# A fused group norm and attention kernel: chunks of the maximum, score tiles and denominators put in another order in the middle of each image's slot

### Which function is being tuned?

```python
xn = group_norm(x, gamma, beta)          # 8 groups, x is (8, 32, 32, 64)
xf = xn.reshape(B, N, C)                 # N = 1024, C = 64
q = xf @ wq + bq
k = xf @ wk + bk
v = xf @ wv + bv
attn = jnp.einsum('bnc,bmc->bnm', q, k) * scale
attn = jax.nn.softmax(attn, axis=-1)
out = jnp.einsum('bnm,bmc->bnc', attn, v)
out = out @ wp + bp
return (xf + out).reshape(B, H, W, C)
```

### Which lines change?

In slots 1 to 6 chunk 3 goes ahead of the wait for the sums and of the denominators; chunk 4 stands between tiles 4 and 5, chunk 5 between the values of tile 0 and tile 6, and chunk 6 between tile 7 and the values of tile 1. On VectorE the turning of the denominators goes from behind the maximum of chunk 5 to behind that of chunk 3. No instruction is added or taken away.

```diff
                 reduce_chunk(p, 2, wide)
                 reduce_chunk(p, 3, wide)
+                turn_denominators(b - 1, misc)
                 reduce_chunk(p, 4, wide)
                 if exists(s):
                     later_steps(s)
                 reduce_chunk(p, 5, wide)
-                turn_denominators(b - 1, misc)
                 reduce_chunk(p, 6, wide)
                 if exists(z):
                     copy_means(b)
@@
                 next_max_chunk(p, 2)
                 next_tile(b, 2)
                 next_tile(b, 3)
+                next_max_chunk(p, 3)
                 if b >= 2:
                     pe.wait_ge(y_done, b - 1)
                 else:
                     pe.wait_ge(var_eps_done, 4)
                 pe.wait_ge(sum_done, SUMS * b)
                 denominators(b - 1, prob_sum[(b - 1) % 2], misc)
-                next_max_chunk(p, 3)
                 next_tile(b, 4)
+                next_max_chunk(p, 4)
                 next_tile(b, 5)
-                next_max_chunk(p, 4)
                 weigh_values(b, 0)
+                next_max_chunk(p, 5)
                 next_tile(b, 6)
-                next_max_chunk(p, 5)
                 next_tile(b, 7)
+                next_max_chunk(p, 6)
                 weigh_values(b, 1)
                 weigh_values(b, 2)
                 if exists(z):
                     pe.wait_ge(sum_T_done, z)
                     pe.wait_ge(den_turned, b)
                     group_mean(z, misc[:, MEAN_COL])
-                next_max_chunk(p, 6)
                 if exists(s):
                     pe.wait_ge(xn_done, s)
                     pe.wait_ge(exp_done, T * b + T - 1)
```

### Where does the old version spend its time?

One profiled execution on the slowest core, in us unless ns is written; L12 is line 12 of the kernel. 1 busy time (PEld: TensorE's weight loads), 2 busy tenths in 40 slices (PEclk: granted clock), 3 DMA queues, 4 the chain that ended last, 5 costly groups with the idle time before them and its releaser, 6 DMA issues.

```text
span 184.9 us, 3211 instructions
## 1 busy us (share of the span) xinstructions
PE 174.3 (94%) x1208; PEld 91.7 (50%) x1208; DVE 135.2 (73%) x191; ACT 113.5 (61%) x180; POOL 143.1 (77%) x85
## 2 busy tenths in 40 slices
PE   7989979899898999999999999999999999999992
PEld 7857545434543565436634655356533654444432
DVE  3269776578688986897697778898688864719863
ACT  3478296694986379754987188717972574056500
POOL 4249659996899989998999989998999899970000
PEclk9999999999999999999999999999999999999998
DMA  6830000000000001000100010000100010001002
GB/s 117 280 142 4 0 0 0 2 5 2 0 0 4 2 8 51 4 0 2 57 4 2 2 60 0 0 2 20 40 0 1 4 57 0 2 5 57 0 31 82
DMA packets 3262, 4.84 MB, mean 26 GB/s; under 512 B 704, under 2 KB 1328, under 8 KB 3248
## 3 DMA queue, kind: packets, MB, share of 16 engines
q1 hardware_dynamic: 3248, 4.65, 7.8%
HBM read 2.49 MB, written 2.10 MB: 25 GB/s over the span
## 4 chain that ended last, share of the span: by engine, by line
PE 77%; DVE 13%; POOL 4%; ACT 3%; issue 1%; DVEq 0%; ACTq 0%; POOLq 0%
PE attn L858 28%; PE scores L803 24%; PE wide L781 11%; DVE chunk_max L587 11%; POOL prob_sum L296 4%; PE misc L875 4%; PE scores L881 4%; PE misc L866 2%; DVE keyed L573 1%; PE scores L760 1%; ACT probs L435 1%; DVE y_out L736 1%; ACT q_hi L370 1%; PE misc L747 1%; ACT keyed L393 0%
## 5 line engine op out<-in xcount | busy, mean ns | idle before, releaser
L296 POOL TENSOR_TENSOR prob_sum<-prob_sum,probs 128x1024 f32<-128x1024 f32 x42 | 99.9, 2378 | 4.2 <-ACT probs L435 0.2
L587 DVE TENSOR_REDUCE chunk_max<-wide 128x1 fp32r<-128x1024 f32 x60 | 73.1, 1218 | 28.2 <-PE wide L781 28.2
L435 ACT ACTIVATE probs<-scores 128x1024 f32<-128x1024 f32 x64 | 63.4, 1024 | 33.5 <-PE scores L803 33.0
L858 PE MATMUL attn<-probs,values 128*64 128x512 f32 x256 | 61.7, 603 | 0.0
L781 PE MATMUL wide<-k_hi,q_hi 64*128 64x512 f32 x120 | 28.6, 473 | 3.4 <-DVE chunk_max L587 3.1
L858 PEld LDWEIGHTS attn<-probs,values 128*64 128x64 f32 x256 | 15.8, 136 | 25.8 <-issue 23.3
L803 PE MATMUL scores<-q_hi,key_hi 64*128 64x512 f32 x128 | 26.7, 412 | 0.9 <-ACT probs L435 0.8
L803 PE MATMUL scores<-q_lo,key_hi 64*128 64x512 f32 x128 | 25.4, 390 | 0.0
L803 PE MATMUL scores<-q_hi,key_lo 64*128 64x512 f32 x128 | 25.4, 390 | 0.0
L781 PEld LDWEIGHTS wide<-k_hi,q_hi 64*128 64x128 f32 x120 | 11.2, 183 | 25.2 <-DVE chunk_max L587 17.8
L296 POOL TENSOR_TENSOR prob_sum<-probs 128x1024 f32<-128x1024 f32 x7 | 16.8, 2400 | 6.3 <-ACT probs L435 6.3
(11 more groups left out here) (117 smaller groups left out, 177.0 us busy)
## 6 DMA issues: line engine op xcount, KB each, us to landing
x_T<-in_x_turned_dram SPq DMA_DIRECT2D x8, 256.0 KB, 5.6
out_dram<-y_out SPq DMA_DIRECT2D x7, 256.0 KB, 2.0
out_dram<-y_out SPq DMA_DIRECT2D x2, 128.0 KB, 1.7
max_rows<-max_T SPq DMA_DIRECT2D x14, 4.0 KB
packed<-in_packed_dram SPq DMA_DIRECT2D x1, 192.0 KB, 3.9
packed<-in_packed_dram SPq DMA_DIRECT2D x1, 130.5 KB, 2.7
bp_all<-in_bp_dram SPq DMA_DIRECT2D x1, 32.0 KB, 3.9
beta_all<-in_beta_dram SPq DMA_DIRECT2D x1, 32.0 KB, 4.6
```

Source lines behind the costliest of these rows:

```text
L296: nc.gpsimd.tensor_tensor(prob_sum[b % 2][:, :], so_far[:, :], probs[i][:, :], ALU.add).then_inc(sum_done, 1)
L435: nc.scalar.activation(probs[i][:, :], scores[flip_of(b, i)][:, :], ACT.Exp, scale=SCALE).then_inc(exp_done, 1)
L587: nc.vector.reduce_max(chunk_max[:, p, j:j + 1], made_in[:, :], AX.X).then_inc(max_done, 1)
L858: product = nc.tensor.matmul(attn[x_half * C:(x_half + 1) * C, :], values[b][:, t * C:(t + 1) * C], probs[i][:, x_half * HALF:(x_half + 1) ...
```

### What were the times without the change?

| | before |
|---|---|
| median of the runs | 186.47 us |
| the profiled execution: its time, its span | 186.82 us, 184.9 us |
| TensorE (PE) busy | 174.3 us, 94% of the span |
| GpSimd (POOL) busy | 143.1 us, 77% |
| VectorE (DVE) busy | 135.2 us, 73% |
| ScalarE (ACT) busy | 113.5 us, 61% |
| the chain that ended last, by engine | PE 77%, DVE 13%, POOL 4%, ACT 3% |
| maxima of the chunks, DVE L587, 128x1024 | 60 times, mean 1218 ns |
| mean granted clock of TensorE | 0.997 |

### What was expected?

TensorE was taken as the bound, busy 19.77 of a slot's 20.00 us. About +0.65 us in each of slots 1 to 4 (2.6), +0.85 and +0.15 made 3.6 us, taking 186.5 to 190.1 us, range 189.0 to 191.4.

### Did it help?

New time over old: 1.0157, so slower.

| | before | after |
|---|---|---|
| median of the runs | 186.53 us (186.47 where quoted ahead) | 189.53 us |
| the profiled execution: its time, its span | 186.82, 184.9 us | 189.05, 187.2 us |
| PE busy | 174.3 us | 173.3 us |
| POOL busy | 143.1 us | 143.0 us |
| DVE busy | 135.2 us | 136.0 us |

The changed kernel is slower by 1.6%: the ratio is 1.0157, with a 95% interval of 1.0127 to 1.0186. Each median is of four runs and takes in one slow run (190.18 and 192.62 us), while the ratio is of the fast runs alone, whose medians are 186.47 and 189.05 us. The forecast was 190.1 us.

What follows compares the result with a forecast made beforehand.

Steps and rivals of the forecast that it cites:

- The mechanism: At chunk 6 on TensorE: reached at about 75.3 us, right behind tile 7, before the maximum of chunk 5 is ready.
- The size of the wait: TensorE at chunk 6: a new wait of 0.9 to 1.0 us, until the maximum of chunk 5 ends at about 76.2.
- The step that failed: On VectorE: the maximum of chunk 4 begins only some 0.5 us sooner, so that of chunk 5 ends at about 76.2.
- forecast at +0.65 us: Each of slots 1 to 4: about +0.65 us, the sum 1.05 - 0.36 of new waits and time given back.
- what is given back: Waits that end: 0.16 us at chunk 7 and an estimated 0.2 us of group means waiting for the turned denominators.
- the other way that the forecast had named: Maxima of chunks 4 and 5 end early enough, chunk 6 finds no wait, time 184.7 us; chance of faster 0.04.
- where 0.3 had been put: If chunk 6 finds no wait: only the short waits taken away are left, 0.3 us in six slots.
- the 0.2 forecast: Group means on TensorE: an estimated 0.2 us of waiting for the turned denominators is given back.
- 0.1 was forecast: Chunk 4 on TensorE, close behind chunk 3: should wait some 0.1 us more than it did.
- 0.85 was forecast: Slot 5: has no group means and gets back less, so +0.85 us.
- +0.15 was forecast: Slot 6: has no key steps and gets about +0.15 us.

### Why was the prediction right, and which of its terms were off?

**The main cause.** The changed kernel takes 189.53 us against 186.53, because TensorE, which was busy for 19.77 of the 20.00 us of a slot, now stands still for 1.37 to 1.45 us at chunk 6 in each of slots 2 to 5 (slot b is the stretch from chunk 0 of image b + 1 to the next chunk 0). It waits for VectorE's maximum of chunk 5, which stands behind the key steps, the subtraction of 128x384 elements at L573 that prepares image b + 2, and these are held up by a GpSimd sum: they take about 2.5 us in these slots, and 0.55 us where GpSimd's sums were cut short. The changed kernel with chunk 6 alone put back took 185.78 us, faster than before; chunk 6 moved alone made each of slots 1 to 4 about 1.0 us longer than before the change, and slot 5 1.3 us; and the key steps done behind the maximum of chunk 5 instead of ahead of it, with TensorE's order as changed, gave 183.93 us.

**The mechanism was right.** The forecast was that TensorE would come to chunk 6 right behind tile 7, before the maximum that it needs, since the values of tiles 1 and 2 (1.94 us) no longer filled the time between. The trace shows that wait in slots 2 to 5, and no other new wait of its size; in slot 1 it did not arise.

**The size of the wait was not.** It was put at 0.9 to 1.0 us and is 1.45 in slot 2. The step that failed is that the maximum of chunk 5 would end 0.5 us sooner, because the maximum of chunk 4 would. The latter did: counted from chunk 0 of slot 2, it ended at 9.84 us, before at 10.40, and the key steps began 0.54 us sooner. But they took 2.51 us where they had taken 1.94, and ended at 12.28 us, before at 12.25, as the sum beside them ended at 11.87 us, before at 11.83. Their 1.94 us had been read as their own length. It was the rest of a GpSimd sum plus 0.41 us: with GpSimd's sums, all but the first of each image, cut to an eighth of their columns, the key steps took 0.55 us in four of five slots, and 0.88 in the other, behind a short sum. What starts sooner behind a sum that ends at the same time gains nothing.

The Trainium skill, "SBUF — State Buffer", section "SBUF: two separate sides", says that VectorE with two SBUF inputs and GpSimd reading SBUF share one pair of ports as an exclusive lock, held for the whole instruction. By that rule the second of the two waits for the end of the first, and the trace agrees, with 0.41 us between a sum's end and the end of the key steps in the kernels before and after.

**Slot 1 went the other way.** It was forecast at +0.65 us and came out at -1.00. Its key steps began 0.13 us before the end of a sum and took 0.55 us, so chunk 6 had no wait there, while before they had taken 2.51 us in that slot and the group means had waited for the turned denominators, which stood behind them: they began 2.59 us behind the values of tile 1, now 1.77. Only what is given back was left. This is the other way that the forecast had named, that the maximum of chunk 5 ends early enough, and it holds in all five slots once the key steps stand behind that maximum: slots 2 to 4 are then 0.40 us shorter than before the change, where 0.3 had been put.

**What is given back was taken a little too small.** In slot 2 the group means begin 1.77 us behind the values of tile 1, before 2.00, which is 0.23 us for the 0.2 forecast. From the group means to the values of tile 3 it was 2.47 us and is 1.70. Of these 0.77 us, 0.43 is what chunk 6 takes, which is now done earlier; so about 0.34 us came back at chunk 7, where its row before showed 0.16 us of idle time and the forecast took that. The stretch up to the values of tile 0 is 0.15 us longer, for which 0.1 was forecast. These parts, 1.45 + 0.15 - 0.23 - 0.34 = 1.03 us, agree with the 1.01 by which slot 2 grew.

**Slots 5 and 6.** Slot 5 grew by 1.30 us where 0.85 was forecast, by the same short measure of the wait. Slot 6, with no key steps, shrank by 0.3 us where +0.15 was forecast: chunk 7 had waited 0.31 us there and no longer does, and the forecast had counted no such gain.

**The sum.** Forecast: 2.6 + 0.85 + 0.15 = 3.6 us. Measured in the slots: 1.93 in slots 1 to 4 (-1.00 + 1.01 + 0.95 + 0.97), 1.30 and -0.32, together 2.9 us, against 3.0 between the medians. The total lay inside the range by luck in part: slots 2 to 5 grew by 1.4 us more than forecast, as the wait was taken too small in them, and slots 1 and 6, which had the wrong sign, by 2.1 us less.

### What carries over to other kernels?

When an instruction is moved nearer to one that it depends on, look at what the releasing engine has in its list between the two, not only at how long the two themselves take: here one operation of 384 columns on VectorE decided between 189.5 and 183.9 us. Do not take the duration of a VectorE operation on two SBUF operands as its own before looking whether it ends a fixed time behind a GpSimd instruction; if it does, moving it sooner gains nothing as long as it still begins behind the start of that instruction, and it belongs where nobody waits behind it. An operation that has to stand somewhere is cheapest behind the result that the bottleneck engine needs next.

### What was not expected of the hardware?

The same VectorE subtraction of 128x384 elements took 0.55 us with GpSimd's large sums out of the way and up to 2.51 us while one was under way. The maxima, which read PSUM and write one column, kept their 1.22 us beside the same sums. The other engine gives way too, by little: where the key steps went between two sums, the pair of sums took 5.08 us, against 4.93 in slot 2, and GpSimd's subtraction for `key_lo`, issued while the key steps waited, took 1.57 us in slot 2 of the changed kernel against 1.28 in its slot 1, where the key steps were done by then.

Two of the four experiments (chunk 6 moved alone, and the sums cut short) had profiled executions in which the mean granted clock of TensorE was 0.91 in the first 20 us and 0.93 in the 26 us behind them, and which reached slot 1 at 46.1 and 46.0 us, 3.2 us later than the kernel before and 3.7 later than the changed one, with slots as regular as ever after that. In both the clock stood at 0.50 (1.2 GHz) from 28 to 30 us. With chunk 6 alone put back, the clock was 1.00 in the first 20 us and 0.93 in the next 26, and slot 1 began at 43.5 us. What set the clock down stays open. A total of one run can hide 3 us of this sort, and the lengths of the slots do not.
